# A two-layer transformer: second attention with its scores one head ahead, ratios for pairs of heads, and the residual loaded into its place

## The chip, the cores and the metric

The kernel runs on one core of a Trainium2 chip. The time is device microseconds (us) of one execution; the figure before is 1475.09 us, the median of 3 runs (1474.37 to 1479.53). TensorE (PE) multiplies matrices into eight PSUM banks, VectorE (DVE) and ScalarE (ACT) work on rows of 128 partitions, GpSimd (POOL) does small element work and issues some DMAs, SyncE (SP) issues the others.

## The reference

Eight batches of 256 tokens with 256 channels go through two layers, each an attention and a feed-forward, each with a modulated layer norm before and a gated residual behind. The second attention is differential: 16 heads, two score maps each, heads of 8 channels, values of 16.

```
qkv = x @ Wqkv
q1, k1, q2, k2, v = jnp.split(qkv, [C, 2 * C, 3 * C, 4 * C], axis=-1)
lam = jnp.exp(jnp.dot(lambda_q1, lambda_k1)) - jnp.exp(jnp.dot(lambda_q2, lambda_k2)) + LAMBDA_INIT
A1 = _causal_sdpa(q1, k1, v)
A2 = _causal_sdpa(q2, k2, v)
diff = A1 - lam * A2
rms = jnp.sqrt(jnp.mean(diff * diff, axis=-1, keepdims=True) + EPS)
diff = (1.0 - LAMBDA_INIT) * diff / rms
out = diff.transpose(0, 2, 1, 3).reshape(Bx, Tx, Cfull) @ Wproj
...
x = x + ga * out
```

The first layer has plain attention and a feed-forward whose weights are looked up in a table of 16 values; the second layer's feed-forward is a mixture of 8 experts, two per token.

## The kernel before

The program has four stages one after another, each a loop over the 8 batches: attention 0, feed-forward 0 (`chunk` over `FK` slices), attention 1 (`head_step` over `H1` = 16 heads), experts (`chunk` over `EK` slices). Every engine has its own instruction list, written out by hand in this order, and waits on semaphores for the others. There is no planner: an engine does its list in order. Products in float32 are made of three passes over a high and a low half (`three`).

**A head of attention 1.** PE makes both masked score maps for the upper and the lower half of the queries (L1488, L1493), into one of three banks for the lower 256-key half and one of two for the upper. DVE takes the negated maxima (L1113). ACT makes the four exponentials with their sums (L769) into `pc`, part of the tile `work`. DVE takes the reciprocal of the second map's sums (L1123), a ratio of the two sums with lambda (L1125), and adds the second map times that ratio to the first (L1131). PE transposes the result into `bank[4]` (L1501), ACT copies it to `ptf` (L758), PE multiplies with the values (L1515 to L1518). The first map's division and the norm come once a batch, in `output`.

**The order of steps.** Step i of `head_step` does, on PE: scores of head i, transposes of head i-2, value products of head i-3, then what a batch needs once. On ACT: the copy of head i-2, exponentials of head i, once-a-batch work. On DVE: maxima of head i, ratio and difference of head i-1, once-a-batch work. Steps of one batch run into the next: `prev` is the batch that ends, `following` the one that is prepared. The transposes wait for `t_ok` of the head before, as `bank[4]` is single; the scores of the query half with 128 keys wait for the exponentials two heads before, those of the other half for the head that last used their bank.

**Once a batch.** `NORM_AT`, `PREP_AT`, `NARROW_AT`, `OUT_AT`, `DIFF_AT` name the steps at which the statistics of the next input, its transposes, the products for q and k of the next batch (`narrow`, two of them), the end of the last batch's heads (`output`) and its projection stand. The values (12 matmuls into `tr_ps`) come in step 0 behind the heads. After `narrow` SP writes eight row blocks to DRAM (`rows`) and reads them back stacked (`stack`, five DMAs for each half of the heads); the scores of heads 0 and 8 wait for these (`stack_in`).

**The residual.** `finish` adds the stage's result to `x_cur` into `x_out`, then copies `x_next` to `x_cur` (L932); SP then stores `x_out` and loads the batch after next to `x_next` (`exchange`).

**POOL in feed-forward 0.** For each batch it issues the load of `x_early` (L557), computes `rstd` (L455), clears a piece of the stacks (L563) and splits a piece of the expert weights (L522, L523).

## Time and profile before

| what | us |
|---|---|
| median of 3 runs | 1475.09 |
| the profiled execution, its own time | 1481.51 |
| its span in the trace | 1479.9 |
| PE busy, of the span | 1318.6 (89%) |
| DVE busy | 1120.7 (76%) |
| ACT busy | 809.2 (55%) |
| POOL busy | 384.6 (26%) |
| PE busy from 684 to 838 (feed-forward 0) | 122.90 of 154 |
| PE busy from 838 to 1226 (attention 1) | 316.36 of 388 |
| PE busy from 1260 to 1480 (experts) | 206.36 of 220 |

The span is that of the instructions; the profiled execution's own time has 1.6 us around it and lies 6.4 us above the median. Times in rows are us from the span's start. A busy share over the whole span mixes stages with different limits, so the stage that the change touches is read by itself, by engine and in order of time. A bracket at a row's end is idle time of the engine just before it, and who ended it. Matmuls are pipelined, so the distance from start to start says more than the length of one.

### The profile page before, as it was taken

To read this page: it belongs to the slowest core of one execution; us is meant where nothing else is said; L and a number is where in the kernel's file an instruction comes from. 1 tells how busy PE (TensorE), PEld (TensorE's weight loads), DVE (VectorE), ACT (ScalarE), POOL (GpSimd) and SP (SyncE) were. 2 spreads that over 40 slices of the span, in tenths; PEclk is the share of its full clock that TensorE was granted. 3 is DMA by queue.
4 is the path that set the end of the run, shared out by engine and by line. 5 is a ranking of instruction groups with operands and counts; after the bars stand their busy time and mean duration, and the time that the engine had idled before them with its cause. 6 is when DMAs were issued, how large, how long until landed. Compare 5 with 4: busy or idle time off the path is not lost.

```text
span 1479.9 us, 30768 instructions
## 1 busy us (share of the span) xinstructions
PE 1318.6 (89%) x10052; PEld 1256.5 (85%) x10052; DVE 1120.7 (76%) x2721; ACT 809.2 (55%) x2584; POOL 384.6 (26%) x305
## 2 busy tenths in 40 slices
PE   5999999999999999997898588888888777999997
PEld 5989999999999999996888577777777776999997
DVE  5778888887878788885667488887888874666665
ACT  4555555555555555554333378876787872333333
POOL 1003424150605142342434123212220223111111
PEclk9999999999999999998999889998999986999999
DMA  6410101010000000012221533334332400000101
GB/s 215 143 53 4 32 0 32 0 32 0 14 18 14 18 14 18 14 56 91 89 68 43 157 114 109 103 96 138 92 105 79 128 16 28 22 21 23 41 21 36
DMA packets 49324, 84.99 MB, mean 57 GB/s; under 512 B 4832, under 2 KB 23824, under 8 KB 49232
## 3 DMA queue, kind: packets, MB, share of 16 engines
q1 hardware_dynamic: 43648, 62.41, 14.2%
q0 software_dynamic: 5488, 22.01, 4.9%
q8 instruction: 24, 0.39, 0.1%
q14 instruction: 20, 0.16, 0.0%
q10 hardware_dynamic: 144, 0.02, 0.0%
HBM read 56.89 MB, written 30.15 MB: 59 GB/s over the span
## 4 chain that ended last, share of the span: by engine, by line
PE 51%; DVE 26%; issue 12%; ACT 5%; POOL 4%; DMA 1%; DVEq 0%; ACTq 0%; POOLq 0%; SPq 0%
PE bank L1304 40%; DVE nmax L1113 6%; DVE work L1131 3%; PE bank L1401 2%; ACT bank L684 2%; DVE work L1001 1%; DVE ratio L1125 1%; PE bank L1488 1%; DVE nmax L976 1%; DVE pt L1011 1%; POOL W L523 1%; DVE h L916 1%; PE bank L1318 1%; PE bank L1493 1%; ACT work L769 1%
## 5 line engine op out<-in xcount | busy, mean ns | idle before, releaser
L1304 PE MATMUL bank<-h,W 128*128 128x256 f32 x3360 | 470.4, 291 | 21.4 <-DVE h L916 15.2
L1304 PEld LDWEIGHTS bank<-h,W 128*128 128x128 f32 x3360 | 429.3, 195 | 26.7 <-issue 22.0
L487 POOL TENSOR_TENSOR raw<-raw 128x660 f32<-128x660 f32 x105 | 173.3, 1651 | 283.0 <-DVE raw L994 279.1
L769 ACT ACTIVATE work<-bank,nmax 128x128 f32<-128x128 f32 (+1 forms) x512 | 209.2, 429 | 39.9 <-DVE nmax L1113 39.7
L1113 DVE TENSOR_REDUCE nmax<-bank 128x2 f32<-128x256 f32 (+1 forms) x256 | 129.7, 548 | 63.0 <-PE bank L1493 62.9
L679 ACT ACTIVATE ot<-bank 128x256 fp32r<-128x256 f32 x128 | 49.4, 386 | 203.5 <-PE bank L1304 203.5
L455 POOL TENSOR_TENSOR rstd<-ve,mhalf 128x2 f32<-128x2 f32 x33 | 24.3, 736 | 493.3 <-DVE ve L892 493.3
L684 ACT ACTIVATE bank<-bank,nmax 128x256 f32<-128x256 f32 x256 | 114.4, 447 | 33.9 <-DVE nmax L976 33.5
L1304 PE MATMUL bank<-qk 128*128 128x256 f32 x768 | 116.3, 288 | 16.1 <-DVE work L1001 16.1
L1304 PE MATMUL bank<-W,h 128*128 128x512 f32 (+1 forms) x480 | 125.0, 384 | 0.0
L1304 PE MATMUL bank<-pt,W 128*128 128x256 f32 x816 | 120.7, 286 | 1.6 <-DVE pt L1239 1.6
L1304 PEld LDWEIGHTS bank<-qk 128*128 128x128 f32 x768 | 102.3, 194 | 20.6 <-issue 20.6
L1304 PE MATMUL bank<-pt,v 128*128 128x256 f32 x768 | 116.4, 288 | 2.9 <-DVE pt L1011 2.8
L1304 PE MATMUL bank<-ot,W 128*128 128x256 f32 x768 | 114.2, 285 | 3.0 <-DVE ot L981 3.0
L806 ACT ACTIVATE work<-bank 128x256 f32<-128x256 f32 x88 | 33.8, 384 | 147.5 <-PE bank L1304 147.5
L1501 PE MATMUL bank<-ident,work 128*128 128x128 f32 x384 | 70.7, 296 | 46.4 <-DVE work L1131 44.4
L769 ACT ACTIVATION_READ_ACCUMULATOR work<-bank,nmax 128x1 f32 x512 | 109.5, 214 | 0.0
L1304 PEld LDWEIGHTS bank<-pt,W 128*128 128x128 f32 x816 | 107.8, 194 | 1.8 <-DVE pt L1239 1.8
L1304 PEld LDWEIGHTS bank<-pt,v 128*128 128x128 f32 x768 | 102.1, 193 | 7.2 <-issue 4.5
L671 ACT ACTIVATE qk<-bank 128x512 fp32r<-128x512 f32 x128 | 76.7, 599 | 55.8 <-PE bank L1304 55.8
L1304 PEld LDWEIGHTS bank<-ot,W 128*128 128x128 f32 x768 | 101.2, 192 | 4.0 <-DVE ot L981 4.0
L1131 DVE SCALAR_TENSOR_TENSOR work<-work,ratio 128x128 f32<-128x128 f32 (+1 forms) x256 | 99.1, 428 | 4.5
(174 smaller groups left out, 2685.6 us busy)
## 6 DMA issues: line engine op xcount, KB each, us to landing
stack_rows<-qk SPq DMA_DIRECT2D x64, 256.0 KB, 2.9
x_next<-x_steps SPq DMA_DIRECT2D x32, 256.0 KB, 2.9
W<-stack_rows SPq DMA_DIRECT2D x16, 512.0 KB, 4.2
spare<-x_steps POOLq DMA_DIRECT2D x25, 256.0 KB, 3.2
raw<-wqkv SPq DMA_DIRECT2D x12, 512.0 KB, 4.3
x_steps<-xn SPq DMA_DIRECT2D x24, 256.0 KB, 2.1
v<-stack_rows SPq DMA_DIRECT2D x32, 128.0 KB, 4.5
W<-stack_rows SPq DMA_DIRECT2D x32, 128.0 KB, 4.5
```

Of the source, the lines that this page charges most:

```text
L455: nc.gpsimd.tensor_tensor(rstd[:, :], ve[:, :], mhalf[:, 0:TT], ALU.pow).then_inc(rstd_ok, 1)
L487: nc.gpsimd.tensor_tensor(decoded, decoded, entries(j), ALU.add).then_inc(pchain, 1)
L671: nc.scalar.activation(qk[:, i % 2, 0].rearrange("p m n -> p (m n)"), bank[i % 2][:, :], ACT.Copy).then_inc(qk_hi, 1)
L679: nc.scalar.activation(ot[:, n % 4, 0, :], bank[4][:, 0:T], ACT.Copy).then_inc(o_hi, 1)
L684: last = nc.scalar.activation(bank[2][:, t * T:(t + 1) * T], bank[2][:, t * T:(t + 1) * T], ACT.Exp, bias=nmax[:, n % 2, t:t + 1], accum_o ...
L769: last = nc.scalar.activation(pc[:, i % 2, m, t * P:t * P + keys], scores(i, t)[:, m * keys:(m + 1) * keys], ACT.Exp, bias=nmax1[:, i % 2, ...
L806: nc.scalar.activation(sg[:, k % 2, :], bank[k % 3][:, 0:T], ACT.Silu).then_inc(eg_silu, 1)
L1113: last = nc.vector.tensor_reduce(nmax1[:, i % 2, t, :], scores(i, t)[:, 0:2 * keys].rearrange("p (m n) -> p m n", m=2), AX, ALU.max, negat ...
L1131: last = nc.vector.scalar_tensor_tensor(out=pc[:, n % 2, 0, lo:hi], in0=pc[:, n % 2, 1, lo:hi], scalar=ratio[:, n % 2, t:t + 1], in1=pc[:, ...
L1304: ins = nc.tensor.matmul(ps, w(j, wp), m(j, mp), start=(first and j == 0 and a == 0), stop=(last and j == n - 1 and a == 2), **kw)
L1401: last = nc.tensor.transpose(bank[3][:, k * T + q * P:k * T + (q + 1) * P], probs[:, n % 2, q, k * P:(k + 1) * P], ident[:, :])
L1501: last = nc.tensor.transpose(bank[4][:, k * P:(k + 1) * P], pc[:, n % 2, 0, lo:lo + P], ident[:, :])
```

## The change

Seven things are changed. (1) `pc` has four places for heads instead of two; the two new ones lie in `pt_f`, which shares its memory with `pt` of the feed-forwards. (2) PE's step i makes the transposes of head i-3, then the scores of head i+1 (in the last step those of the next batch's head 0), then the value products of head i-4. (3) ACT's step i makes the exponentials of head i first, and behind them the copy of head i-3. (4) DVE's step i makes the differences of head i-2; in every even step it first makes reciprocal and ratio for heads i-2 and i-1 in one instruction each. (5) Once-a-batch work stands a step later, and between the transposes and the projection, and between this and the residual, is a step more. (6) The values of batch 0 and the scores of its head 0 stand ahead of the loop. (7) From feed-forward 0 on, `finish` makes no copy: SP loads the next residual straight to `x_cur`; and POOL issues the next `x_early` load behind `rstd`, ahead of clearing and splitting.

On PE, in attention 1, a step before and now (`bank4` takes the transposes, `bank7` the value products, the other banks the scores):

```order
L1488 MATMUL bank0<-W 128x256 [waits e_exp]
L1488 MATMUL bank0<-W 128x256
L1493 MATMUL bank0<-mask_r,ident_r 128x2x128
L1488 MATMUL bank5<-W 128x128 [waits e_exp]
L1488 MATMUL bank5<-W 128x128
L1493 MATMUL bank5<-mask_r,ident_r 128x256
L1501 MATMUL bank4<-ident,work 128x128 [waits t_ok,e_diff]
L1501 MATMUL bank4<-ident,work 128x128 x2
L1515 MATMUL bank7<-work,raw 128x128 [waits t_ok]
L1516 MATMUL bank7<-work,raw 128x128
L1518 MATMUL bank7<-work,raw 128x128
```

This is the kernel before; the same step of the changed kernel on PE:

```order
L1533 MATMUL bank4<-ident,work 128x128 [waits t_ok,e_diff]
L1533 MATMUL bank4<-ident,work 128x128 x2
L1518 MATMUL bank1<-W 128x256 [waits e_exp]
L1518 MATMUL bank1<-W 128x256
L1523 MATMUL bank1<-mask_r,ident_r 128x2x128
L1518 MATMUL bank2<-W 128x128 [waits e_exp]
L1518 MATMUL bank2<-W 128x128
L1523 MATMUL bank2<-mask_r,ident_r 128x256
L1551 MATMUL bank7<-work,raw 128x128 [waits t_ok]
L1552 MATMUL bank7<-work,raw 128x128
L1554 MATMUL bank7<-work,raw 128x128
```

The scores have moved behind the transposes and ahead of the value products; in one step they now belong to a head four after that of the transposes, where they belonged to one two after it.

On ACT, in the same stage, two steps before (`raw<-bank4` is the copy of a head's transposes, `den1` the sums):

```order
L758 ACTIVATE raw<-bank4 128x384 [waits av_done,t_full]
L769 ACTIVATE work,den1<-bank2,nmax1 128x128 [waits e_max]
L769 ACTIVATE work,den1<-bank2,nmax1 128x128
L769 ACTIVATE work,den1<-bank3,nmax1 128x256 x2
L758 ACTIVATE raw<-bank4 128x384 [waits av_done,t_full]
L769 ACTIVATE work,den1<-bank5,nmax1 128x128 [waits e_max]
L769 ACTIVATE work,den1<-bank5,nmax1 128x128
L769 ACTIVATE work,den1<-bank0,nmax1 128x256 x2
```

And two steps of ACT now:

```order
L776 ACTIVATE pt_f,den1<-bank2,nmax1 128x128 [waits e_max]
L776 ACTIVATE pt_f,den1<-bank2,nmax1 128x128
L776 ACTIVATE pt_f,den1<-bank3,nmax1 128x256 x2
L785 ACTIVATE raw<-bank4 128x384 [waits av_done,t_full]
L776 ACTIVATE pt_f,den1<-bank5,nmax1 128x128 [waits e_max]
L776 ACTIVATE pt_f,den1<-bank5,nmax1 128x128
L776 ACTIVATE pt_f,den1<-bank0,nmax1 128x256 x2
L785 ACTIVATE raw<-bank4 128x384 [waits av_done,t_full]
```

The copy that frees `bank4` stood ahead of a step's exponentials and stands behind them now.

On POOL, in feed-forward 0, one batch before (`spare` is the place of `x_early`; a `MEMSET` clears, `CAST` and `TENSOR_TENSOR` split):

```order
L455 TENSOR_TENSOR rstd<-ve,mhalf 128x2 [waits var_ok]
L563 MEMSET v 128x1024
L522 CAST W<-raw 128x512 [waits staged2,pchain2]
L523 TENSOR_TENSOR W<-raw,W 128x512 [waits pchain2]
L522 CAST W<-raw 128x512 [waits pchain2]
L523 TENSOR_TENSOR W<-raw,W 128x512 [waits pchain2]
L537 DMA raw<-w_gu 128x1024 [waits pchain2]
L557 DMA spare<-x_steps 128x2x256 [waits x_store,xn_ok]
```

And the same batch on POOL now:

```order
L465 TENSOR_TENSOR rstd<-ve,mhalf 128x2 [waits var_ok]
L568 DMA spare<-x_steps 128x2x256 [waits x_store,xn_ok]
L580 MEMSET v 128x1024
L532 CAST W<-raw 128x512 [waits staged2,pchain2]
L533 TENSOR_TENSOR W<-raw,W 128x512 [waits pchain2]
L532 CAST W<-raw 128x512 [waits pchain2]
L533 TENSOR_TENSOR W<-raw,W 128x512 [waits pchain2]
L547 DMA raw<-w_gu 128x1024 [waits pchain2]
```

The load, and with it the wait for the normalized rows (`xn_ok`), has moved from the batch's end to behind `rstd`.

The diff, without context lines and without the step numbers of the tails; the moved body of the scores is shown once:

```diff
-NORM_AT, PREP_AT, NARROW_AT, OUT_AT, DIFF_AT = 0, 3, (5, 7), 3, 9
-pt = sb("pt", [P, 2, 2, TT, T], F32R)
+with nc.sbuf_tensor("pt", [P, 2, 2, TT, T], F32R) as pt:
+    pass
+pt_f = sb("pt_f", [P, 2048])
-pc = work[:, 0:1536].rearrange("p (s m n) -> p s m n", s=2, m=2)
+pc_places = (work[:, 0:768], work[:, 768:1536], pt_f[:, 0:768], pt_f[:, 768:1536])
+def pc(i):
+    return pc_places[i % 4].rearrange("p (m n) -> p m n", m=2)
-e_rec, e_rec1, e_rat = sem("e_rec", 2), sem("e_rec1", H1), sem("e_rat", H1)
+e_rec, e_rec1, e_rat = sem("e_rec", 2), sem("e_rec1", H1 // 2), sem("e_rat", H1 // 2)
-    def exchange(s, dst):
+    def exchange(s, dst, place=x_cur, ahead_by=1):
-        sp.dma_start(x_next[:, :, :], x_steps[s + 2]).then_inc(x_load, 16)
+        sp.dma_start(place[:, :, :], x_steps[s + ahead_by]).then_inc(x_load, 16)
-    with sp.Fori(0, 2 * B - 1) as s:
+    with sp.Fori(0, B) as s:
+        exchange(s, x_steps[s + B], x_next, 2)
+        stored(s)
+    with sp.Fori(B, 2 * B - 1) as s:
-    for b in range(B):
+    def next_input(b):
-        if b == 0:
-            pool.wait_ge(raw2_used, NB)
-            for j in range(RING):
-                fetch(j)
+    next_input(0)
+    pool.wait_ge(raw2_used, NB)
+    for j in range(RING):
+        fetch(j)
+    for b in range(B):
+        if b < B - 1:
+            next_input(b + 1)
+        else:
+            pool.wait_ge(xn_ok, at(xn_ok, 2 * B))
-        n = i - 2
-        if n >= 0 and cur or n < 0 and prev:
-            act.wait_ge(t_full, at(t_full, b, n))
-            act.wait_ge(av_done, at(av_done, b, n - 2))
-            nc.scalar.activation(ptf[:, n % 2, :], bank[4][:, 0:384], ACT.Copy).then_inc(t_ok, 1)
-        if i == 2 and cur:
-            act.wait_ge(v1_full, at(v1_full, b))
-            act.wait_ge(av_done, at(av_done, b - 1, H1 - 1))
-            nc.scalar.activation(v1[:, :, :].rearrange("p t n -> p (t n)"), tr_ps[:, :], ACT.Copy
-                                 ).then_inc(v1_ok, 1)
-                    last = nc.scalar.activation(pc[:, i % 2, m, t * P:t * P + keys],
+                    last = nc.scalar.activation(pc(i)[:, m, t * P:t * P + keys],
-                                                bias=nmax1[:, i % 2, t, m:m + 1],
+                                                bias=nmax1[:, i % 4, t, m:m + 1],
+        n = i - 3
+        if n >= 0 and cur or n < 0 and prev:
+            act.wait_ge(t_full, at(t_full, b, n))
+            act.wait_ge(av_done, at(av_done, b, n - 2))
+            nc.scalar.activation(ptf[:, n % 2, :], bank[4][:, 0:384], ACT.Copy).then_inc(t_ok, 1)
+        if i == 3 and cur:
+            act.wait_ge(v1_full, at(v1_full, b))
+            act.wait_ge(av_done, at(av_done, b - 1, H1 - 1))
+            nc.scalar.activation(v1[:, :, :].rearrange("p t n -> p (t n)"), tr_ps[:, :], ACT.Copy
+                                 ).then_inc(v1_ok, 1)
-        if i == DIFF_AT + 2 and prev:
+        if i == DIFF_AT + 3 and prev:
-        nc.vector.tensor_tensor(x_out[:, :, :], x_cur[:, :, :],
-                                tr_ps[:, :].rearrange("p (t n) -> p t n", t=TT), ALU.add).then_inc(dcom2, 1)
-        dve.wait_ge(dcom2, at(dcom2, s))
-        nc.vector.tensor_copy(x_cur[:, :, :], x_next[:, :, :]).then_inc(x_moved, 1)
+        add = nc.vector.tensor_tensor(x_out[:, :, :], x_cur[:, :, :],
+                                      tr_ps[:, :].rearrange("p (t n) -> p t n", t=TT), ALU.add)
+        if late:
+            add.then_inc(x_moved, 1)
+        else:
+            add.then_inc(dcom2, 1)
+            dve.wait_ge(dcom2, at(dcom2, s))
+            nc.vector.tensor_copy(x_cur[:, :, :], x_next[:, :, :]).then_inc(x_moved, 1)
-                last = nc.vector.tensor_reduce(nmax1[:, i % 2, t, :],
+                last = nc.vector.tensor_reduce(nmax1[:, i % 4, t, :],
-        n = i - 1
+        n = i - 2
-            dve.wait_ge(e_exp, at(e_exp, b, 2 * n + 1))
-            nc.vector.reciprocal(rden1[:, n % 2, :], den1[:, n % H1, :, 1]).then_inc(e_rec1, 1)
-            dve.wait_ge(e_rec1, at(e_rec1, b, n))
-            nc.vector.scalar_tensor_tensor(out=ratio[:, n % 2, :], in0=den1[:, n % H1, :, 0],
-                                           scalar=nlam[:, 0:1], in1=rden1[:, n % 2, :], op0=ALU.mult,
-                                           op1=ALU.mult).then_inc(e_rat, 1)
-            dve.wait_ge(e_rat, at(e_rat, b, n))
+            if n % 2 == 0:
+                pair = slice(n % H1, n % H1 + 2)
+                dve.wait_ge(e_exp, at(e_exp, b, 2 * n + 3))
+                nc.vector.reciprocal(rden1[:, :, :], den1[:, pair, :, 1]).then_inc(e_rec1, 1)
+                dve.wait_ge(e_rec1, at(e_rec1, b, n // 2))
+                nc.vector.scalar_tensor_tensor(out=ratio[:, :, :], in0=den1[:, pair, :, 0],
+                                               scalar=nlam[:, 0:1], in1=rden1[:, :, :], op0=ALU.mult,
+                                               op1=ALU.mult).then_inc(e_rat, 1)
+                dve.wait_ge(e_rat, at(e_rat, b, n // 2))
-                    out=pc[:, n % 2, 0, lo:hi], in0=pc[:, n % 2, 1, lo:hi],
-                    scalar=ratio[:, n % 2, t:t + 1], in1=pc[:, n % 2, 0, lo:hi], op0=ALU.mult, op1=ALU.add)
+                    out=pc(n)[:, 0, lo:hi], in0=pc(n)[:, 1, lo:hi],
+                    scalar=ratio[:, n % 2, t:t + 1], in1=pc(n)[:, 0, lo:hi], op0=ALU.mult, op1=ALU.add)
-            if i == (H1 // 2 + 1, 0)[half] and (cur, prev)[half]:
+            if i == (H1 // 2 + 2, 0)[half] and (cur, prev)[half]:
-        if i == DIFF_AT + 4 and prev:
+        if i == DIFF_AT + 5 and prev:
+            tail(*range(7, DIFF_AT + 6))
+    def values(b):
+        for t in range(TT):
+            last = three(tr_ps[:, t * C:(t + 1) * C], lambda j, a: h[:, a, j, t * P:(t + 1) * P],
+                         lambda j, a: WV1[:, a, j, :], CC)
+        last.then_inc(v1_full, 1)
+    def score(b, i):
+        g = i // 4
+        if i % 8 == 0:
+            pe.wait_ge(stack_in[i // 8], at(stack_in[i // 8], b, 5 * 16 - 1))
+        for t in (1, 0):
+            pe.wait_ge(e_exp, at(e_exp, b, 2 * scores_before(i) + 1 if t else 2 * (i - 2)))
+            keys = (t + 1) * P
+            for m in range(2):
+                nc.tensor.matmul(scores(i, t)[:, m * keys:(m + 1) * keys],
+                                 q_stack(i)[:, m * T + t * P:m * T + (t + 1) * P],
+                                 k_all[:, g, m * T:m * T + keys], start=(m == 0), stop=False,
+                                 skip_group_check=True)
+            masked = scores(i, t)[:, 0:2 * keys].rearrange("p (m n) -> p m n", m=2)[:, :, keys - P:]
+            last = nc.tensor.matmul(masked, ident_r[:, :], repeat(mask_r[:, :], 1, 2),
+                                    start=False, stop=True, skip_group_check=True)
+        last.then_inc(e_full, 1)
...
-        n = i - 2
+        n = i - 3
-                last = nc.tensor.transpose(bank[4][:, k * P:(k + 1) * P], pc[:, n % 2, 0, lo:lo + P],
+                last = nc.tensor.transpose(bank[4][:, k * P:(k + 1) * P], pc(n)[:, 0, lo:lo + P],
-        n = i - 3
+        if cur and i + 1 < H1:
+            score(b, i + 1)
+        elif cur and following:
+            score(b + 1, 0)
+        n = i - 4
-        if i == 0 and cur:
-            if prev:
-                pe.wait_ge(x_moved, at(x_moved, b + 2 * B - 2))
-            for t in range(TT):
-                last = three(tr_ps[:, t * C:(t + 1) * C], lambda j, a: h[:, a, j, t * P:(t + 1) * P],
-                             lambda j, a: WV1[:, a, j, :], CC)
-            last.then_inc(v1_full, 1)
+        if i == 0 and cur and prev:
+            pe.wait_ge(x_moved, at(x_moved, b + 2 * B - 2))
+            values(b)
-        if i == DIFF_AT + 1 and prev:
+        if i == DIFF_AT + 2 and prev:
-        if i == DIFF_AT + 3 and prev:
+        if i == DIFF_AT + 4 and prev:
+    values(0)
+    score(0, 0)
```

## Rows read from the trace of the kernel before

**Rows 1.** 838 to 1226: busy us of PE, PEld, DVE, ACT, POOL; granted clock; DMA.
```profile
838.00:1226.00 388.00, 316.36 (x2346) 296.42 (x2345) 322.43 (x927) 300.69 (x1212) 87.82 (x60) 0.92 0.35 99
```

**Rows 2.** Who waited for whom, 840 to 1140: total us, times, longest.
```profile
DVE nmax L1113 <- PE bank L1493: 37.5, 25, 3.9
PE bank L1501 <- DVE work L1131: 33.0, 49, 2.0
```

**Rows 3.** Timeline of DVE: start, length, line, operation, count, idle before.
```profile
838.64 1.02 DVE L1113 TENSOR_REDUCE nmax<-bank 128x2 f32<-128x256 f32 x2 [12.32 <-PE bank L1493]
...
851.12 1.58 DVE L914 CAST h<-h_f 128x512 fp32r<-128x512 f32 x1
...
878.67 1.02 DVE L1113 TENSOR_REDUCE nmax<-bank 128x2 f32<-128x256 f32 x2
879.61 0.16 DVE L1123 RECIPROCAL rden<-den 128x2 f32<-128x2 f32 x1
...
880.06 0.75 DVE L1131 SCALAR_TENSOR_TENSOR work<-work,ratio 128x128 f32<-128x128 f32 x2
...
884.90 1.02 DVE L1113 TENSOR_REDUCE nmax<-bank 128x2 f32<-128x256 f32 x2
...
938.66 0.73 DVE L901 TENSOR_SCALAR spare<-spare,mv,rstd 128x256 f32<-128x256 f32 x2
...
944.65 1.02 DVE L1113 TENSOR_REDUCE nmax<-bank 128x2 f32<-128x256 f32 x2 [1.81 <-PE bank L1493]
...
1174.39 1.02 DVE L1113 TENSOR_REDUCE nmax<-bank 128x2 f32<-128x256 f32 x2
...
1223.67 0.74 DVE L1131 SCALAR_TENSOR_TENSOR work<-work,ratio 128x128 f32<-128x128 f32 x2
```

**Rows 4.** Timeline of ACT: exponentials L769, copy L758, result L657.
```profile
945.71 0.37 ACT L769 ACTIVATE work<-bank,nmax 128x128 f32<-128x128 f32 x1 [0.16 <-DVE nmax L1113]
...
969.05 0.85 ACT L657 ACTIVATE y_t<-bank,gate_now 128x256 f32<-128x256 f32 x2
...
977.82 0.36 ACT L769 ACTIVATE work<-bank,nmax 128x128 f32<-128x128 f32 x1
...
979.48 0.49 ACT L758 ACTIVATE raw<-bank 128x384 f32<-128x384 f32 x1
```

**Rows 5.** Timeline of PE: a `narrow`, scores, transposes, the next scores, residual transposes.
```profile
953.98 1.67 PE L1304 MATMUL bank<-h,W 128*128 128x256 f32 x12
955.48 0.40 PE L1488 MATMUL bank<-W 128*128 128x256 f32 x2
...
956.02 0.33 PE L1493 MATMUL bank<-mask_r,ident_r 128*128 128x256 f32 x1
956.19 0.49 PE L1501 MATMUL bank<-ident,work 128*128 128x128 f32 x3
...
957.11 0.49 PE L1488 MATMUL bank<-W 128*128 128x256 f32 x2
...
970.03 0.65 PE L1327 MATMUL bank<-ident,y_t 128*128 128x128 f32 x4 [0.17 <-ACT y_t L657]
```

**Rows 6.** Groups by line and shape, 800 to 1150: busy us, mean ns, idle.
```profile
L1078 DVE TENSOR_TENSOR qk<-bank,qk 128x512 fp32r<-128x512 f32 x15 | 10.3, 684 | 1.9 <-ACT qk L741 1.9
```

**Rows 7.** Timeline of all engines in a batch of feed-forward 0.
```profile
745.37 0.94 POOL L563 MEMSET v<- 128x1024 f32 x1
...
745.46 1.68 DVE L901 TENSOR_SCALAR spare<-spare,mv,rstd 128x256 f32<-128x256 f32 x2
...
747.19 0.66 PE L1318 MATMUL bank<-ident,spare 128*128 128x128 f32 x4 [1.09 <-DVE spare L901]
```

**Rows 8.** Timeline of SP's DMA issues: the last row blocks, the stacked q.
```profile
959.21 1.18 SPq L394 DMA_DIRECT2D stack_rows<-qk  x2
...
965.21 1.87 SPq L412 DMA_DIRECT2D v<-stack_rows  x4
```

**Rows 9.** DMA issues of the page: count, KB each, us to landing.
```profile
v<-stack_rows SPq DMA_DIRECT2D x32, 128.0 KB, 4.5
```

More of the change, by code:

```diff
@@ L28 @@
 EK = EI // P
[L29 removed]
+NORM_AT, PREP_AT, NARROW_AT, OUT_AT, DIFF_AT = 0, 4, (6, 8), 4, 10
 LO_ROWS = ((2, 3), (1, 3))
@@ L816, in tail @@
                     head_step(B, i, cur=False, following=False)
-            tail(0, 1, 2)
+            tail(0, 1, 2, 3)
             for k in range(EK):
                 if k == 3:
-                    tail(*range(3, DIFF_AT + 3))
+                    tail(*range(4, DIFF_AT + 4))
                 chunk(0, k, prev=False)
@@ L1476, in _ @@
                 chunk(B, k, cur=False)
-            def head_step(b, i, cur=True, prev=True, following=True):
-                if cur:
-                    g = i // 4
-                    if i % 8 == 0:
-                        pe.wait_ge(stack_in[i // 8], at(stack_in[i // 8], b, 5 * 16 - 1))
-                    for t in (1, 0):
-                        pe.wait_ge(e_exp, at(e_exp, b, 2 * scores_before(i) + 1 if t else 2 * (i - 2)))
-                        keys = (t + 1) * P
-                        for m in range(2):
-                            nc.tensor.matmul(scores(i, t)[:, m * keys:(m + 1) * keys],
-                                             q_stack(i)[:, m * T + t * P:m * T + (t + 1) * P],
-                                             k_all[:, g, m * T:m * T + keys], start=(m == 0), stop=False,
-                                             skip_group_check=True)
-                        masked = scores(i, t)[:, 0:2 * keys].rearrange("p (m n) -> p m n", m=2)[:, :, keys - P:]
-                        last = nc.tensor.matmul(masked, ident_r[:, :], repeat(mask_r[:, :], 1, 2),
-                                                start=False, stop=True, skip_group_check=True)
-                    last.then_inc(e_full, 1)
-                n = i - 2
@@ L1629, in _ @@
             router(0)
-            tail(2)
+            tail(2, 3)
             for k in range(EK):
                 if k == 3:
-                    tail(*range(3, DIFF_AT + 4))
+                    tail(*range(4, DIFF_AT + 5))
                 chunk(0, k, prev=False)
```

5 lines of the change are left out of this document (2 added, 3 removed).

## The prediction, made before the changed kernel ran

> **What bounds the kernel now.** I read the busy times by stage first. Attention 1 takes 388 us, and in it no engine is full: PE 316, DVE 322, ACT 301 [rows 1]. So it is bounded by the engines waiting for one another in turn, and the list of waits says who: DVE's maxima wait 37.5 us for PE's scores and PE's transposes 33.0 us for DVE's differences, in 300 us [rows 2]. Then the timelines, in order of time. A plain step, with nothing of the once-a-batch work in it, is three steps in 878.67 to 884.90 us, 2.08 each, and DVE is full in it: maxima 0.94 (878.67 to 879.61), reciprocal and ratio 0.45 (to 880.06), so 0.69 for the difference [rows 3]. ACT needs 1.66 from exponentials to copy and 0.49 for the copy, 2.15 at most [rows 4]; PE 1.63 from scores to scores [rows 5]. All three are near each other. A batch is longer than its 16 plain steps (33.3): from head 0 of the second batch (884.90) to head 0 of the last (1174.39) are six batches of 48.25. The first takes 46.3 (from 838.64) and the last 50.0, to the end of its last difference at 1224.41 [rows 3]. Together 385.8 us. The 15 us beyond plain steps are once-a-batch work on one engine for which the two others wait, since the order of before lets nobody run ahead: from a difference to the scores that stand behind its transposes, PE must do transposes, value products and all inserted work while DVE has one step to do.
>
> **The change, part by part.** All is worked out in the profiled execution's terms, 1481.5 us (span 1479.9 and 1.6 around it), 6.4 above the median.
>
> Ratios for pairs: one reciprocal and one ratio fewer for two heads, 64 times 0.45 = 29 us of DVE work. DVE's plain share of a head falls from 2.08 to about 1.85 (3.7 for two heads). The new instructions are twice as wide, but at 4 columns; I cost that at nothing, and ACT's 2.15 would hide it. This is not the gain, as DVE is no longer what a plain step waits for.
>
> Scores ahead, and the copy behind the exponentials: here a new circle closes. The transposes of head i-3 wait for `t_ok` of head i-4, whose copy now stands in ACT's list behind the exponentials of head i-1; these wait for the maxima of i-1, these for the scores of i-1; and the scores of i+1 stand on PE right behind those transposes. So two steps cannot take less than: scores 0.87 (955.48 to 956.35) [rows 5], about 0.05 to the maxima, maxima to exponentials 1.06 (944.65 to 945.71) [rows 3, 4], exponentials to copy 1.66, copy 0.49 [rows 4], ACT's end to PE's start 0.13 (969.90 to 970.03) [rows 4, 5], and the transposes 0.31, a third of the 0.92 that three transposes and six value products take (956.19 to 957.11) [rows 5]. That is 4.57, say 4.6: 2.30 a plain step, 0.22 more than now. Queued behind the waiting transposes are the scores, for which DVE waits. Sixteen steps cost 36.8.
>
> Against this, DVE now has 0.45 to spare in each step, PE 0.67, ACT 0.15, and inserted work is absorbed up to that; PE has two steps to make good, as scores stand ahead of value products and inserted work. I walked one batch with the rules above (each engine's list in order, start at the latest of what it waits for). Where a piece has no row I take one of its shape: 0.68 for DVE over 128x512 [rows 6], 0.73 for two over 128x256 [rows 3], 0.85 for ACT's two over 128x256 [rows 4], 1.5 for twelve matmuls (953.98 to 955.48) [rows 5]. Beyond the circle, pairs of steps lose: steps 0 and 1, statistics of 1.3 (0.73 and four small) ahead of the maxima, 0.9; 2 and 3, normalization and the copy of the values, 0.5; 4 and 5, `output`, the copies of h and its two halves, 1.0; 6 and 7, first `narrow`, 0.8; 8 and 9, second `narrow`, where ACT waits for its product in front of the next exponentials, 1.4; 10 and 11, 0.2; 12 and 13, projection and result, 1.1; 14 and 15 nothing. Sum 5.9, batch 42.7. The walk leaves PE no wait for the values' division (`output` is now done before PE comes to the value products) and none for the split of the projection, which has a step more.
>
> The first batch I take at the same 42.7: it has nothing of an older batch, but POOL's clearing slows DVE in it (a cast of 1.58) [rows 3]. The last has no `narrow` but ends only with its last pair; also 42.7. Eight batches are 341.6 against 385.8: 44 us less.
>
> Feed-forward 0: POOL clears (745.37) while DVE normalizes, which then takes 1.68, and PE's transposes idle 1.09 for it [rows 7]; alone it took 0.73 [rows 3]. Now POOL first waits for the normalization and issues a load, so up to 0.95 a batch goes, 7.6 in eight. But POOL's clearing and splitting come that much later and reach toward the cast of h, for which PE waits next; the nearest row of such a meeting is the cast of 1.58, against 0.68 for its shape [rows 3, 6], 0.9 a batch the other way. Bounds: 7.6 gained, about nothing left. I take 3. The Trainium skill (SBUF — State Buffer, section SBUF: two separate sides) has the rule: the second port pair of VectorE is shared with GpSimd as an exclusive lock, held for a whole instruction. By that rule the later splits of GpSimd would block the cast and the gain here would be nearly nothing; the stretched 1.68 and 1.58 agree with the lock, but no run here shows where the later pieces fall.
>
> Residual in its place: DVE loses one copy a batch and its wait. In the loops other engines hide it, and I cost it at nothing there; if DVE were the bound it would give eight copies in attention 1. Behind the last addition nothing hides it: at most the 0.68 of its shape [rows 6], I take 0.5. SP's load to `x_cur` has a whole batch to land. Values and scores of batch 0 ahead of the loop: PE stands idle there until 838 for the stacks [rows 3], so nothing.
>
> Sum: 44 + 3 + 0.5 = 47.5, so 1434 for a profiled execution and 1475.1 - 47.5 = 1428 for the median. If the circle is 0.3 longer or shorter than its rows, 8 x 8 x 0.3 = 19 us go with it.
>
> **Rivals.**
>
> *The engines' sums decide.* If the circle closes less tightly than I think, a batch falls to what the fullest engine does: PE 316/8 = 39.5, ACT 37.6, DVE 40.3 - 8 x 0.45 = 36.7 [rows 1]. At 39.5 the stage takes 316, 70 less: 1402. For it: four places for exponentials. Against it: `bank4` is single, and each row of the circle is there.
>
> *The stacks come late.* Scores of head 0 now stand a step earlier, the second `narrow` a step later. From the split that frees the last row blocks to the landing of the last stacked q pass 11.9 us: issue at 959.21 [rows 8], the fourth of the q issues at about 966.6 [rows 8], 4.5 to land [rows 9], 971.1. The walk leaves 14.2 between. If crowded DMAs take 5 us more, PE waits 2.7 in seven batches, 19 us: 1447. Against it: 2.3 in hand.
>
> *It does not pay.* The longer plain step eats what the inserted work gives back: at 2.64 a step (48.25 - 5.9 = 42.3 over 16), a circle of 5.3, attention 1 is as long as now, and the time is 1472.
>
> *Slower.* The same circle, from 5.4 on. At 5.6 a batch is 44.8 + 5.9 = 50.7, 2.5 more than now, 20 in eight, less 3.5 elsewhere: 1491. The place is the transposes' wait for `t_ok`. For it: the copy also waits for `av_done`, and if PE, late by 1.5 of inserted work, brings each transposition late, ACT stops in front of the copy with the next exponentials behind it. Against it: the value products that it asks for are two heads older.
>
> **How the numbers follow.** Forecast 0.62, sums 0.13, stacks 0.11, does not pay 0.07, slower 0.07. A change under 0.5% (7 us) cannot be told from none. The first three are faster by more: 0.86; 0.07 and 0.07 for the others. The likeliest has its own range of 1409 to 1448 from the circle's 19 us and feed-forward 0. The range asked for goes from 1408 to 1456: it leaves out most of the sums' case and both last ones, 0.2 together.
>
> **What will show it.** Right: plain steps of about 2.3 from maxima to maxima (before 2.08), DVE idle in front of its maxima, PE's transposes waiting for ACT's copy, which hardly stood among the waits before; batches of 42 to 43; no PE wait for `output` or the projection's split; the normalization in feed-forward 0 at 0.73. Wrong: plain steps at 2.1 or less (then the circle does not bind), PE waiting for `stack_in` at each batch's start, or batches over 46 with plain steps over 2.5.

## The result, and the profile after

The changed kernel takes 1434.45 us (median of four runs, 1433.31 to 1434.88), the kernel before in the same session 1477.18 (four runs, 1474.37 to 1479.53): a ratio of 0.971, 95% interval 0.9688 to 0.9733. The forecast was 1428, so 47 less than the 1475.1 known then; measured are 42.7 less.

The profiled execution after has a span of 1433.1 us, 46.8 less than before's 1479.9. The stages, from their first and last rows:

| stretch | before | after | difference | forecast |
|---|---|---|---|---|
| start to PE's first product of feed-forward 0 | 687.3 | 683.1 | -4.2 | 0 |
| from there to the first maxima of attention 1 | 151.3 | 144.5 | -6.8 | -3 |
| attention 1 (first maxima to last difference) | 385.8 | 352.1 | -33.7 | -44 |
| from there to the end | 255.5 | 253.4 | -2.1 | -0.5 |

The first line is taken as no effect of the change: the code is the same there, and the profiled execution of before lies 4.3 us above the median of its kernel while the other one lies at its median. Without it 42.6 remain, which is the measured difference of the medians. Where in that stretch the 4.2 lie was not looked into.

Attention 1, by the windows (us of the stretch, busy us of PE, PEld, DVE, ACT and POOL with their instructions, granted clock, DMA share, GB/s), answers to [rows 1]: the whole stage, one regular batch, and three pieces of that batch in order.

```profile
827.60:1179.70 352.10, 293.21 (x2317) 279.37 (x2317) 301.91 (x792) 290.49 (x1209) 88.22 (x60) 0.95 0.37 108
1049.87:1094.27 44.40, 37.38 (x303) 35.90 (x302) 37.98 (x101) 36.65 (x152) 9.02 (x5) 0.96 0.38 110
1054.00:1057.50 3.50, 2.73 (x24) 2.52 (x23) 3.28 (x9) 3.01 (x15) 0.77 (x1) 1.00 0.27 74
1057.50:1061.40 3.90, 3.73 (x19) 3.73 (x20) 3.83 (x10) 2.60 (x11) 1.03 (x1) 0.56 0.00 1
1061.40:1064.70 3.30, 1.89 (x17) 1.70 (x16) 2.15 (x6) 3.01 (x11) 0.00 (x0) 1.00 0.00 0
```

Again no engine is full: in a batch of 44.4 DVE is busy 38.0, PE 37.4, ACT 36.7. Who waits for whom has changed, though. The waits from 840 to 1140 (engine, line, releaser: us in total, times, longest), against [rows 2]:

```profile
PE bank L1533 <- ACT raw L785: 47.1, 61, 1.4
DVE nmax L1134 <- PE bank L1523: 21.5, 42, 1.5
ACT h_f L661 <- PE bank L1341: 9.8, 6, 2.0
DVE h L931 <- ACT h_f L661: 7.2, 6, 1.5
```

PE's transposes (L1533), which before waited for DVE's differences, now wait for ACT's copy (L785): that is the wait for `t_ok` which the prediction named. DVE's wait for scores fell from 37.5 to 21.5. DVE's timeline, to be held against [rows 3]: the maxima of the first head of the stage, then every second one in the plain steps of batch 0, head 0 of two regular batches, and the last difference.

```profile
827.60 1.02 DVE L1134 TENSOR_REDUCE nmax<-bank 128x2 f32<-128x256 f32 x2 [13.20 <-PE bank L1523]
...
858.93 1.02 DVE L1134 TENSOR_REDUCE nmax<-bank 128x2 f32<-128x256 f32 x2 [0.37 <-PE bank L1523]
...
863.49 1.02 DVE L1134 TENSOR_REDUCE nmax<-bank 128x2 f32<-128x256 f32 x2 [0.42 <-PE bank L1523]
...
868.05 1.02 DVE L1134 TENSOR_REDUCE nmax<-bank 128x2 f32<-128x256 f32 x2 [0.41 <-PE bank L1523]
...
1001.95 1.02 DVE L1134 TENSOR_REDUCE nmax<-bank 128x2 f32<-128x256 f32 x2 [0.17 <-PE bank L1523]
...
1046.36 1.02 DVE L1134 TENSOR_REDUCE nmax<-bank 128x2 f32<-128x256 f32 x2 [0.16 <-PE bank L1523]
...
1056.36 1.02 DVE L1134 TENSOR_REDUCE nmax<-bank 128x2 f32<-128x256 f32 x2 [0.22 <-PE bank L1523]
...
1059.89 1.02 DVE L1134 TENSOR_REDUCE nmax<-bank 128x2 f32<-128x256 f32 x2
...
1062.69 0.43 DVE L931 CAST h<-h_f 128x512 fp32r<-128x512 f32 x1 [1.12 <-ACT h_f L661]
...
1063.76 1.01 DVE L1134 TENSOR_REDUCE nmax<-bank 128x2 f32<-128x256 f32 x2
...
1179.04 0.66 DVE L1154 SCALAR_TENSOR_TENSOR pt_f<-pt_f,ratio 128x128 f32<-128x128 f32 x2
```

Two plain steps take 4.56 (858.93 to 863.49, 863.49 to 868.05), 2.28 each, where before one took 2.08: a plain step got longer and a batch shorter. The batches are 42.4 and 43.1 (the first two), then 44.4 each (1001.95 to 1046.36; the last one 44.5). The forecast was 42.7. The prediction gives its walk in pairs of steps, and one pair stands out: from the maxima of head 4 to those of head 6 pass 7.40 (1056.36 to 1063.76) where it had 5.6. The long step in it is the second, 3.87 (1059.89 to 1063.76): DVE idles 1.12 in it for ACT's h.

What PE does ahead of that step stands in its timeline:

```profile
1057.67 0.90 PE L1533 MATMUL bank<-ident,work 128*128 128x128 f32 x3 [0.77 <-ACT raw L785]
...
1060.92 0.67 PE L1341 MATMUL bank<-ident,spare 128*128 128x128 f32 x4
1061.43 0.49 PE L1533 MATMUL bank<-ident,pt_f 128*128 128x128 f32 x3
```

After 0.77 of idle the three transposes take 0.90; 3.8 us later the same instructions take 0.49. The granted clock of the stretch between is 0.56, near the lower of the two levels, with 1.00 on both sides (windows above). So the transposes of the next input (1060.92), for which ACT and then DVE wait, come late. The second batch has no such fall:

```profile
870.04:913.10 43.06, 36.00 (x303) 34.29 (x301) 38.39 (x100) 37.14 (x155) 13.42 (x10) 1.00 0.39 116
```

Its clock is 1.00 throughout, and its step from head 5 to head 6 takes 2.65 (883.62 to 886.27); the six batches with the fall have 3.83 to 3.97. Whether the clock is really the cause was also asked of an experiment.

In feed-forward 0, against [rows 7]: POOL's root, clearing and last split, DVE's normalization and cast, and PE's transposes.

```profile
737.40 0.72 POOL L465 TENSOR_TENSOR rstd<-ve,mhalf 128x2 f32<-128x2 f32 x1 [6.47 <-DVE ve L909]
...
738.15 0.74 DVE L918 TENSOR_SCALAR spare<-spare,mv,rstd 128x256 f32<-128x256 f32 x2
...
738.94 0.66 PE L1341 MATMUL bank<-ident,spare 128*128 128x128 f32 x4 [0.15 <-DVE spare L918]
...
739.94 0.97 POOL L580 MEMSET v<- 128x1024 f32 x1
...
743.71 1.35 POOL L533 TENSOR_TENSOR W<-raw,W 128x512 fp32r<-128x512 f32 x1
...
744.79 0.57 DVE L931 CAST h<-h_f 128x512 fp32r<-128x512 f32 x1 [0.87 <-PE bank L1327]
...
752.71 0.72 POOL L465 TENSOR_TENSOR rstd<-ve,mhalf 128x2 f32<-128x2 f32 x1 [6.48 <-DVE ve L909]
```

The same root in two batches before:

```profile
744.70 0.72 POOL L455 TENSOR_TENSOR rstd<-ve,mhalf 128x2 f32<-128x2 f32 x1 [8.40 <-DVE ve L892]
...
760.80 0.72 POOL L455 TENSOR_TENSOR rstd<-ve,mhalf 128x2 f32<-128x2 f32 x1 [8.41 <-DVE ve L892]
```

The normalization takes 0.74 instead of 1.68, PE idles 0.15 for it instead of 1.09, and a batch is 15.31 (737.40 to 752.71) instead of 16.10. The cast of h meets only the end of POOL's last split: 0.57, where it took 0.43 before.

### The profile page after: what moved, and what is told of

The parts are those of the page before. It is cut to its first block, busy times and chain, and to the rows that moved or that the text cites. A ratio compares the mean times of both kernels' runs of the same rounds, so it can differ in the third digit from the quotient of the medians.

```text
span 1433.1 us, 30623 instructions
## 1 busy us (share of the span) xinstructions
PE 1295.9 (90%) x10052; PEld 1239.6 (86%) x10052; DVE 1077.8 (75%) x2569; ACT 800.3 (56%) x2584; POOL 385.6 (27%) x305
## 4 chain that ended last, share of the span: by engine, by line
PE 57%; DVE 17%; ACT 13%; issue 8%; POOL 2%; DMA 1%; SPq 0%; DVEq 0%; ACTq 0%; POOLq 0%
PE bank L1327 43%; ACT pt_f L776 4%; ACT work L776 3%; PE bank L1424 3%; PE bank L1533 2%; ACT bank L701 2%; DVE nmax L1134 2%; PE bank L1518 2%; DVE work L1022 2%; ACT raw L785 1%; DVE nmax L997 1%; PE bank L1523 1%; DVE pt L1032 1%; ACT h_f L661 1%; DVE h L933 1%
## 5 line engine op out<-in xcount | busy, mean ns | idle before, releaser
L1134 DVE TENSOR_REDUCE nmax<-bank 128x2 f32<-128x256 f32 (+1 forms) x256 | 130.2, 551 | 37.9 <-PE bank L1523 37.5
L776 ACT ACTIVATE work<-bank,nmax 128x128 f32<-128x128 f32 (+1 forms) x256 | 104.9, 435 | 30.4 <-DVE nmax L1134 30.2
L776 ACT ACTIVATE pt_f<-bank,nmax 128x128 f32<-128x128 f32 (+1 forms) x256 | 104.7, 430 | 12.1 <-DVE nmax L1134 12.0
L989 DVE TENSOR_TENSOR qk<-bank,qk 128x512 fp32r<-128x512 f32 x128 | 87.6, 685 | 12.6 <-ACT qk L688 12.5
L1250 DVE TENSOR_TENSOR work<-work,bank 128x256 f32<-128x256 f32 x88 | 37.0, 421 | 75.1 <-ACT work L823 74.8
```

What stands on the lines that cost most here:

```text
L776: last = nc.scalar.activation(pc(i)[:, m, t * P:t * P + keys], scores(i, t)[:, m * keys:(m + 1) * keys], ACT.Exp, bias=nmax1[:, i % 4, t, ...
L989: nc.vector.tensor_tensor(qk[:, i % 2, 1].rearrange("p m n -> p (m n)"), bank[i % 2][:, :], qk[:, i % 2, 0].rearrange("p m n -> p (m n)"). ...
L1134: last = nc.vector.tensor_reduce(nmax1[:, i % 4, t, :], scores(i, t)[:, 0:2 * keys].rearrange("p (m n) -> p m n", m=2), AX, ALU.max, negat ...
L1250: nc.vector.tensor_tensor(gated(k), sg[:, k % 2, :], bank[k % 3][:, T:2 * T], ALU.mult).then_inc(eg_up, 1)
```

## The experiments

Nine kernels were run, each in three rounds against the kernel before; ratios are to it. Attention 1 is read from their profiles as above.

| kernel | median us | ratio, 95% interval | attention 1 |
|---|---|---|---|
| changed kernel | 1434.45 | 0.971, 0.9688 to 0.9733 | 352.1 |
| copy ahead of exponentials | 1403.6 | 0.9504, 0.9479 to 0.9529 | 320.9 |
| scores ahead of transposes | 1405.66 | 0.9505, 0.9483 to 0.9528 | 323.7 |
| scores twice in two steps | 1428.5 | 0.9666, 0.9644 to 0.9689 | 344.0 |
| POOL's old order | 1442.39 | 0.9763, 0.974 to 0.9786 | 352.3 |
| single ratios | 1435.32 | 0.9724, 0.9693 to 0.9755 | 352.4 |
| copy ahead, single ratios | 1417.31 | 0.9601, 0.957 to 0.9633 | 335.8 |
| copy ahead and scores ahead | 1441.6 | 0.9775, 0.9727 to 0.9823 | 362.4 |
| copy ahead, h and rows a step earlier | 1416.73 | 0.9602, 0.9572 to 0.9632 | 335.0 |
| copy ahead, scores in their own step | 1426.5 | 0.966, 0.9624 to 0.9696 | 346.9 |

**The circle, opened at ACT.** The copy of head i-3 goes back ahead of the exponentials of head i; all else stays as changed.

```diff
 def head_step(b, i, ...):        # ACT
+    n = i - 3
+    if ...: wait t_full, av_done; activation(ptf[n % 2], bank[4], Copy) -> t_ok
     if cur: exponentials of head i
-    n = i - 3
-    if ...: wait t_full, av_done; activation(ptf[n % 2], bank[4], Copy) -> t_ok
```

> The changed kernel with one thing undone: ACT's copy of the transposed head i-3 stands ahead of the exponentials of head i again, not behind them. My theory, the circle: the plain step of 2.28 us (4.56 for two) is set by PE's transposes waiting for that copy, which stands behind exponentials. Ahead of them, the circle is open, and the plain step falls to what ACT needs by itself, 2.15. 16 x 0.13 is 2.1 us a batch, 17 in eight, less what inserted ACT work then costs that the slack of 0.13 hid: 10 to 17 us less than the changed kernel, about 1417 to 1424 us. The 47 us that PE waits for this copy in 300 us fall below 20. Rival, that the order of ACT is not what binds: the plain step stays at 2.28 and the time at 1434 within 4 us. Second rival: the copy now stands in front of the next exponentials and waits for the transposes there, so that steps get longer: over 1438.

Measured 1403.6, 31 less than the changed kernel: the mechanism as expected, the size double. DVE's timeline in the plain steps of batch 0 (every second maxima), the window of the last two of them, then a wait from 840 to 1110:

```profile
855.06 0.95 DVE L1134 TENSOR_REDUCE nmax<-bank 128x2 f32<-128x256 f32 x2
...
858.93 1.02 DVE L1134 TENSOR_REDUCE nmax<-bank 128x2 f32<-128x256 f32 x2
...
862.92 1.01 DVE L1134 TENSOR_REDUCE nmax<-bank 128x2 f32<-128x256 f32 x2
```

```profile
858.93:862.92 3.99, 3.35 (x28) 3.11 (x28) 3.67 (x11) 3.99 (x19) 0.00 (x0) 1.00 0.82 240
```

```profile
DVE nmax L1134 <- PE bank L1523: 3.8, 6, 1.3
```

The 47 us for which PE waited for the copy are gone, and DVE waits 3.8 for scores. Two plain steps take 3.87 and 3.99, so at most 2.0 each, and ACT is busy all through them (3.99 of 3.99). My 0.13 a step rested on 2.15 for ACT, which counts the copy at its full length; from start to start ACT needs 2.0, and 0.28 in sixteen steps would be 4.5. A regular batch is 39.6 against 44.4. By place the 4.8 are these: 1.2 in the step before the maxima of head 6, whose slow clock is gone too (1.00 from 1026.07 to 1065.67), and 3.9 in the nine steps from the maxima of head 7 to the end of the batch (20.1 against 24.0), less 0.3 by which the first five steps are longer. Nine steps at 0.28 are 2.5; that the rest is inserted work for which only the open circle has slack is likely, but was not tried.

**The circle, opened at PE.** The scores of head i+1 ahead of the transposes of head i-3.

```diff
 def head_step(b, i, ...):        # PE
+    score(b, i + 1)              # or score(b + 1, 0)
     n = i - 3
     if ...: wait e_diff, t_ok; three transposes of head n -> t_full
-    score(b, i + 1)              # or score(b + 1, 0)
```

> The changed kernel with one thing altered on PE: in each step the scores of head i+1 stand ahead of the transposes of head i-3, not behind them. It opens the same circle at another place: the scores, for which DVE's maxima wait, no longer stand behind transposes that wait for ACT's copy. By the theory of the circle the plain step falls from 2.28 to ACT's 2.15 and the time by 10 to 17 us, to 1417 to 1424. PE's wait for the copy remains, but the scores are done before it, and DVE waits for scores less than 21 us in 300. If ACT's order alone is at fault (the copy late by itself, the scores not held up by it), the time stays at 1434 within 4 us.

Measured 1405.7, the same as the first within what the runs tell apart, with the order of ACT untouched. PE still waits 16.6 for the copy there, DVE 5.1 for scores (840 to 1110). So the copy is not too late by itself; it is late for the scores that stood behind the transposes. That two different edits, each of which breaks the same circle at another link, give the same 30 us shows the circle as the cause. Part of the 30 comes by way of the clock, which is low for some 4 us in six batches while the circle is closed; the next experiment asks for its price.

**The clock.** The scores of the next head are computed twice where PE would idle.

```diff
 def head_step(b, i, ...):        # PE
+    if cur and i in (3, 4):
+        score(b, i + 1, twice=True)   # same matmuls, no signal
     n = i - 3
```

> The changed kernel with the scores of the next head computed twice in steps 4 and 5 of a batch's 16 (i = 3 and 4): once more ahead of the transposes, where PE otherwise idles 0.77 to 0.96 us for ACT's copy, and again at their place. The result of the first is overwritten. It asks about the 1.3 us that the step before the maxima of head 6 is longer than my walk (3.93 against 2.65), in six of eight batches. Theory, the clock: after those idles the granted TensorE clock stands at 0.51 to 0.52 for 3 us, and transposes, scores and the product for h take twice their time there. With PE busy in them the clock stays near 1, and about 1.3 x 6 = 8 us go, less what the doubled scores stretch (0.87 each where the idle is 0.8 to 1.0): 1426 to 1432 us. Rival, that the step is long by its inserted work (the copies of h for which PE and DVE wait in turn): the clock may rise but the time stays or grows by up to 2 x 0.87 x 8 = 14 us: 1434 to 1448.

Measured 1428.5, 6.0 less, with more work on PE; its four executions (1424.9 to 1429.4) all lie below the four of the changed kernel. The windows of one batch and of the step in question:

```profile
1042.97:1086.09 43.12, 37.20 (x315) 35.70 (x313) 38.15 (x100) 36.66 (x153) 9.01 (x5) 1.00 0.39 116
1050.60:1054.10 3.50, 3.50 (x33) 3.50 (x33) 2.87 (x8) 3.00 (x15) 0.77 (x1) 1.00 0.22 75
```

The clock is 1.00 through the batch, the step before the maxima of head 6 takes 2.65 instead of 3.87, as in the second batch of the changed kernel, and the one from head 7 to head 8 takes 2.26 instead of 2.65. A batch is 43.1 and attention 1 8 us shorter. The doubled scores have a price of their own: the step from head 3 to head 4 takes 2.30 instead of 1.89. So the slow clock had made the long step.

**Feed-forward 0.** POOL's order as before the change; the residual stays loaded in place.

```diff
 for b in range(B):               # POOL
+    next_input(b)
     rstd_stage(B + b + 1)
-    next_input(b + 1)            # waits for the normalization
     memset(zeros[b]); job(b)
```

> The changed kernel with POOL's order in feed-forward 0 as it was before: the load of the next input stands ahead of the root of a batch, and the clearing right behind the root. The residual loaded in place stays. Theory: the 6.5 us that feed-forward 0 gained come from POOL's clearing no longer lying beside DVE's normalization: with the old order the normalization takes about 1.68 again (now 0.73), PE idles 1.1 for it, a batch is 16.1 instead of 15.3, and the time is 1434 + 6 = 1440 to 1442. Rival: the gain comes from the residual copy that DVE no longer makes in this stage; then the time stays at 1434 within 2 us and a batch at 15.3, whatever the normalization takes.

Measured 1442.4, 7.9 more. The three engines at one batch (POOL's root, DVE's normalization, PE's transposes):

```profile
739.06 0.72 POOL L465 TENSOR_TENSOR rstd<-ve,mhalf 128x2 f32<-128x2 f32 x1 [8.41 <-DVE ve L906]
...
739.81 1.68 DVE L915 TENSOR_SCALAR spare<-spare,mv,rstd 128x256 f32<-128x256 f32 x2
...
741.55 0.66 PE L1338 MATMUL bank<-ident,spare 128*128 128x128 f32 x4 [1.08 <-DVE spare L915]
...
755.16 0.72 POOL L465 TENSOR_TENSOR rstd<-ve,mhalf 128x2 f32<-128x2 f32 x1 [8.42 <-DVE ve L906]
```

A batch is 16.10 again (739.06 to 755.16), the normalization 1.68 and PE's idle time 1.08. By this profile the stretch up to attention 1 is 150.6, 6.1 more than in the changed kernel, of whose 6.8 all but 0.7 are so POOL's order; attention 1 is as it was. Where the rest of the 7.9 between the medians lies the profile, which is of the fastest of the four executions, does not show. In a batch the copy that DVE no longer makes gave nothing.

**Single ratios, with the circle closed and with it open.** The same edit in the changed kernel and in the one with the copy ahead; it also has DVE wait once a batch for the last head's sums, a wait that the pair had covered.

```diff
-    if n % 2 == 0: reciprocal and ratio for heads n, n + 1
+    reciprocal and ratio for head n
```

> The changed kernel with the reciprocal and the ratio made for each head again, not for two. Theory: with the circle of the copy closed, a plain step has room for them: DVE's plain share rises from 1.85 to 2.30, just the circle's 2.28, so the plain steps stay at about 2.3 and only steps with inserted DVE work (statistics, normalization, halves of h, two row divisions, output) get up to 0.45 longer. That is 0 to 5 steps a batch, 0 to 18 us in eight: 1434 to 1452, taken 1440. Rival, DVE is what the steps wait for: all 64 saved pairs of instructions come back, 29 us: 1463.

> The kernel with the copy ahead of the exponentials (1403.6 us), with single reciprocals and ratios as well. Theory: with the circle open DVE and ACT set the steps, so the 0.45 of DVE in each step, 29 us in all, are felt far more than with the circle closed: plain steps go from 2.15 to 2.30 or more, 19 us, and the steps with inserted DVE work by up to 0.45, 10 us more: 1422 to 1433. Rival: ACT alone sets the steps (2.15) and DVE has room: within 8 us, 1403 to 1411.

In the changed kernel they cost 0.9 us, within the noise, at the low end of what was expected; attention 1 is 352.4 against 352.1. With the circle open they cost 13.7 (attention 1 335.8 against 320.9), less than the 19 to 29 expected but well over 8. The 29 us were worked out from start to start; DVE's busy time in the stage grows by 20.4 (301.9 to 322.3) in the one and 24.9 (297.4 to 322.2) in the other. So much the same DVE work is worth nothing or about half its size by what else the step waits for.

**Both openings at once.**

> Both ways of opening the circle at once: the copy ahead of the exponentials, and the scores ahead of the transposes. Theory: either opens it, and the plain step is already ACT's 2.15, so both together bring nothing more: 1400 to 1407 us. Rival: each leaves a part (with the copy ahead, DVE still waits 3.8 us for scores and PE 18 us in front of transposes; with the scores ahead, PE waits 40 us for ACT's copy), and together the batch falls from 39.6 toward ACT's sum of 37.6: up to 16 us less, 1388 to 1398.

Neither: 1441.6, 38 and 36 more than one alone. ACT's and PE's timelines show a new circle, of one step.

```profile
1103.55 0.49 ACT L775 ACTIVATE raw<-bank 128x384 f32<-128x384 f32 x1 [2.16 <-PE bank L1537]
...
1105.85 0.49 ACT L775 ACTIVATE raw<-bank 128x384 f32<-128x384 f32 x1 [0.20 <-PE bank L1537]
...
1108.14 0.49 ACT L775 ACTIVATE raw<-bank 128x384 f32<-128x384 f32 x1 [0.20 <-PE bank L1537]
```

```profile
1100.11 2.30 PE L1327 MATMUL bank<-W,h 128*128 128x256 f32 x12
...
1104.79 0.44 PE L1518 MATMUL bank<-W,v 128*128 128x128 f32 x2 [0.32 <-ACT work L781]
...
1105.24 0.49 PE L1537 MATMUL bank<-ident,pt_f 128*128 128x128 f32 x3
```

PE's second scores wait for a bank that ACT's exponentials have just read; the transposes stand behind those scores, the copy waits for the transposes (0.20 idle), and the next exponentials stand behind the copy. That goes round in 2.3 (1105.85 to 1108.14), with nothing to spare for inserted work: the product for the values (1100.11) holds the copy up by 2.16. The clock has a share in that: the product takes 2.30 here and 1.68 elsewhere (1048.81 in the changed kernel), and the granted clock from 1098.0 to 1101.5 is 0.52. That this circle makes the 36 to 38 us is argued from these rows; no run opens it.

**h and the rows a step earlier**, with the copy ahead: `PREP_AT, NARROW_AT = 3, (5, 7)` for `4, (6, 8)`.

> The kernel with the copy ahead of the exponentials (1403.6 us), with the preparation of h in step 3 and the two narrow projections in steps 5 and 7, a step earlier each, as they stood before the change. It asks whether the stacked rows come late now that a batch is 39.6 us (PE waits 3.6 us for them, in 3 of the batches): theory, they then land a step (about 2.1 us) earlier and that wait goes, 2 to 4 us less: 1399 to 1402. Rival: the batches that are longer (43.8 and 41.5 against 39.6) are so by POOL's splitting of weights beside DVE (a pair of differences took 1.87 there, 0.75 elsewhere), which stays, and the earlier h waits for the copy of the values in the same step: 1403 or up to 8 us more.

Measured 1416.7, 13 more: the rival, and beyond its upper end. PE's timeline in one batch shows a price; the copy of the values (L789) stands in the same step, and the transposes of the next input wait for it.

```profile
1049.37 0.66 PE L1341 MATMUL bank<-ident,spare 128*128 128x128 f32 x4 [1.92 <-ACT work L789]
```

Batches like this one take 41.0, 1.1 to 1.4 more than with the copy ahead alone. Behind that idle the granted clock falls as well (0.66 from 1049.3 to 1054.3), and three earlier batches are 2.9 to 3.6 longer; in the second, POOL's splitting lies beside DVE in the step from head 12 (4.55 for 2.18). How the 13 us divide among these was not tried, nor were later places; a step earlier is worse.

That POOL makes a step longer is also to be seen in the kernel with the copy ahead. Its POOL and DVE timelines in the fourth batch:

```profile
977.87 1.32 POOL L533 TENSOR_TENSOR W<-raw,W 128x512 fp32r<-128x512 f32 x1
...
978.07 1.87 DVE L1154 SCALAR_TENSOR_TENSOR pt_f<-pt_f,ratio 128x128 f32<-128x128 f32 x2
```

Two differences that take 0.73 in the next step (980.79) take 1.87 here and end 0.75 behind the end of POOL's subtraction (979.19). The step is 3.31 for 2.18, the whole batch only 39.9 for 39.6. The batches of 43.8 and 41.5 of which the expectation speaks are not in the trace: from head 0 to head 0 they take 39.6 to 40.5, and the last one 41.7.

**Scores in their own step again**, with the copy ahead: `score(b, i)` at the head of step i, behind the value products and inserted work of step i-1.

> The kernel with the copy ahead of the exponentials (1403.6 us), with the scores of head i computed in step i again, behind the value products and the inserted work of step i-1, and ahead of the transposes of head i-3; values and scores ahead of the loop accordingly. It asks what the scores a head ahead are worth once the circle is open. Theory: PE's inserted pieces (values, two narrow projections and the projection of the result, 1.67 us each, and the two sets of transposes) then stand ahead of the scores for which DVE's maxima wait. PE has about 0.5 of slack in a step, so some 1.1 us four times a batch, 35 in eight, at most; taken half, 1415 to 1430. Rival: the three steps that lie between scores and value products hide it by themselves, and the scores' place is worth nothing: 1400 to 1408.

Measured 1426.5, 23 more: the scores a head ahead are worth up to that much once the circle is open. DVE waits 23.8 for scores from 850 to 1100. Part of it is the clock again, since PE's rows at 1016 to 1017 show four transposes at 1.06, 0.66 elsewhere; how much was not separated.

## Why the prediction was right, and where it was off

*Plain steps.* Forecast 2.30 from a circle of 4.57 to 4.6; measured 2.28 from 4.56. The links are as written. Two plain steps of batch 0, between the transposes that wait for the copy (the maxima of 863.49 stand above):

```profile
862.24 0.52 PE L1533 MATMUL bank<-ident,work 128*128 128x128 f32 x3 [0.69 <-ACT raw L785]
...
862.51 0.48 PE L1518 MATMUL bank<-W 128*128 128x256 f32 x2
...
864.54 0.37 ACT L776 ACTIVATE work<-bank,nmax 128x128 f32<-128x128 f32 x1 [0.46 <-DVE nmax L1134]
...
866.15 0.50 ACT L785 ACTIVATE raw<-bank 128x384 f32<-128x384 f32 x1
...
866.79 0.52 PE L1533 MATMUL bank<-ident,pt_f 128*128 128x128 f32 x3 [0.69 <-ACT raw L785]
```

Transposes to scores take 0.27 (forecast 0.31), scores to maxima 0.98 (0.92), maxima to exponentials 1.05 (1.06), exponentials to copy 1.61 (1.66), copy to transposes 0.64 (0.62): 4.55. PE's transposes wait for the copy 47.1 us in 300, and two experiments that open the circle take 30 us off.

*A batch.* Forecast 42.7, measured 42.4, 43.1 and then 44.4, so 33.7 us in the stage instead of 44. By pairs of steps, the forecast being 4.6 and the pair's loss, in the batches from 1046.36 (changed kernel) and from 1042.97 (scores twice):

| steps | forecast | changed kernel | scores twice |
|---|---|---|---|
| 0, 1 | 5.5 | 5.2 | 5.2 |
| 2, 3 | 5.1 | 4.8 | 5.2 |
| 4, 5 | 5.6 | 7.4 | 6.1 |
| 6, 7 | 5.4 | 5.6 | 5.3 |
| 8, 9 | 6.0 | 6.0 | 6.0 |
| 10, 11 | 4.8 | 5.0 | 5.0 |
| 12, 13 | 5.7 | 5.8 | 5.8 |
| 14, 15 | 4.6 | 4.5 | 4.5 |
| batch | 42.7 | 44.4 | 43.1 |

The step that failed is the walk's pair (4, 5), "`output`, the copies of h and its two halves, 1.0": it took durations of PE at the full clock, and the pair loses 2.8. In six of eight batches the clock is near its lower level in step 4, after PE idled for the copy. That makes the step to head 6 about 1.2 longer in six batches and the one to head 8 0.4 in five: 9.4 of the missing 10.5 us (352.1 against 341.6). Where PE is kept busy the pair still takes 6.1, so 0.5 of its size was wrong without the clock; that the first two pairs are shorter by 0.3 each makes up for it, and this is luck. Luck is also in the total: the stage gave some 10 less than forecast, feed-forward 0 3.8 and the end 1.6 more.

*Ratios for pairs.* "This is not the gain": the single ratios cost 0.9 us.

*Feed-forward 0.* The mechanism was right and the term mis-sized: 3 forecast, 6.8 in the profile, 6.1 by the profile of the experiment and 7.9 by its median, against an upper bound of 7.6. I let half the gain be eaten by a cast of h stretched to 1.58; it met only the last 0.27 of POOL's splitting and went from 0.43 to 0.57. The 0.68 that I took for a cast alone is the row of another operation of its shape, and the 1.58 lay beside a select on POOL (850.85 to 853.92), not beside its clearing. With the lock of the port pair that the Trainium skill describes (SBUF — State Buffer, section SBUF: two separate sides) the pair of differences at 978.07 agrees, which ends as if it had begun at POOL's end. What the section can't say is whether they meet; by the lock I gave a gain of nearly nothing, and measured was almost all of it.

*Residual in its place.* Nothing in the loops, as costed: with POOL's old order a batch of feed-forward 0 has its old 16.10. The stretch behind attention 1 is 2.1 shorter, 0.5 was forecast; the rest was not looked into.

*Waits that were to be absent.* From 827.6 to 1179.7 PE waits 56.7 us for ACT's copy and 1.5 for all else, so there is none for `output`, the projection's split or `stack_in`, and the rival of the late stacks did not come about. A regular batch of the kernel with the copy ahead takes 39.6, near the rival's 39.5 of the engines' sums, but by chance: in it PE is busy 35.7, DVE 36.8, ACT 36.3 (1026.07 to 1065.67), and none is full.

*Slower.* Its place was right, the wait for `t_ok`, its size not: the copy behind the exponentials costs 30 us against the copy ahead of them, and the change gains in spite of it. The version with the copy ahead, 1403.6, beats both kernels.

## What to carry to other kernels

When work is moved on one in-order engine, write down each circle of waits that the new order closes, over all engines, with the number of steps it spans; a circle that binds leaves little room to hide inserted pieces, and two cures for it can close the next one. What an edit saves on an engine counts only where that engine is waited for: the paired ratios were worth 1 us in one order and 14 in another. In a walk by durations, look where PE will idle, since the rows behind it may run at half the clock, as they did here in six batches of eight.
